# Two transformer layers: row copies in two parts, the weights' rounding unit on ScalarE, a later bias load, new instruction orders

**Trace summary.** One profiled execution on the slowest core, in us unless ns is written; L12 is line 12 of the kernel. 1 busy time (PEld: TensorE's weight loads), 2 busy tenths in 40 slices (PEclk: granted clock), 3 DMA queues, 4 the chain that ended last, 5 costly groups with the idle time before them and its releaser, 6 DMA issues.

```text
span 208.2 us, 4229 instructions; the slowest of 8 cores (202.5 to 208.2 us)
## 1 busy us (share of the span) xinstructions
PE 182.2 (88%) x1487; PEld 147.7 (71%) x1487; DVE 169.3 (81%) x355; ACT 97.0 (47%) x184; POOL 90.7 (44%) x134
## 2 busy tenths in 40 slices
...
GB/s 162 235 6 144 158 146 181 162 80 50 1 80 70 0 72 0 1 3 259 45 3 0 0 0 30 126 26 128 154 144 159 7 4 1 3 0 3 50 2 50
DMA packets 11860, 14.30 MB, mean 69 GB/s; under 512 B 1280, under 2 KB 10688, under 8 KB 11840
## 3 DMA queue, kind: packets, MB, share of 16 engines
...
## 4 chain that ended last, share of the span: by engine, by line
PE 47%; DVE 35%; issue 8%; DMA 4%; POOL 3%; ACT 0%; POOLq 0%; SPq 0%; DVEq 0%; ACTq 0%
PE ps L973 5%; DVE negm L1244 5%; PE ps L810 4%; DMA rows<-qk 4%; PE ps L881 4%; DVE q_inv L543 3%; PE ps L860 3%; DVE work L1154 3%; DVE work L557 3%; DVE q_neg L544 3%; PE ps L777 3%; PE ps L821 3%; PE ps L741 2%; PE ps L816 2%; PE ps L856 2%
## 5 line engine op out<-in xcount | busy, mean ns | idle before, releaser
L1244 DVE TENSOR_REDUCE negm<-ps 128x4 f32<-128x768 f32 (+4 forms) x40 | 39.4, 1002 | 11.5 <-PE ps L813 6.7
L1064 ACT ACTIVATE work<-ps 128x1024 f32<-128x1024 f32 (+3 forms) x40 | 32.2, 830 | 20.6 <-PE ps L852 10.1
L669 POOL TENSOR_TENSOR ln_rs<-ln_ve,neg_half 128x1 f32<-128x1 f32 x16 | 9.7, 608 | 57.7 <-DVE ln_ve L1150 57.5
L561 POOL TENSOR_TENSOR work<-work,q_scale 128x768 f32<-128x768 f32 (+4 forms) x18 | 17.4, 970 | 31.7 <-DVE work L558 31.5
L810 PE MATMUL ps<-rows 127*128 127x128 f32 (+3 forms) x64 | 19.9, 416 | 3.5 <-DMA rows<-qk 3.5
L741 PE MATMUL ps<-identb 128*128 128x512 bf16 x57 | 19.2, 467 | 2.2 <-POOLq L624 2.2
L848 PE MATMUL ps<-rows 128*128 128x256 f32 (+1 forms) x96 | 18.1, 315 | 2.5 <-DVE work L1294 1.0
L996 ACT ACTIVATE work<-ps 128x256 f32<-128x256 f32 (+2 forms) x30 | 12.9, 430 | 15.9 <-PE ps L881 10.4
L848 PEld LDWEIGHTS ps<-rows 128*128 128x128 f32 x96 | 14.3, 201 | 5.0 <-issue 2.3
L551 POOL TENSOR_TENSOR work<-work,q_inv 128x768 f32<-128x768 f32 (+4 forms) x18 | 17.3, 963 | 0.0
L881 PE MATMUL ps<-work 128*32 128x256 f32 (+3 forms) x352 | 17.2, 321 | 0.0
...
## 6 DMA issues: line engine op xcount, KB each, us to landing
...
```

The source lines that it names most:

```text
L561: return eng.tensor_tensor(blocks(dst), blocks(xn), per_block(q_scale[w], xn.shape[-1] // BLK), ALU.mult)
L1064: act.activation(dst, head_columns(s, n, heads)[:, :, skip:n], ACT.Exp, scale=HD ** -0.5)\
L1244: dve.tensor_reduce(dst, src, AX_X, ALU.max, negate=True).then_inc(sems["max_done"], 1)
```

**Starting point.**

- time, median of 3 runs: 210.21 us (208.57 to 211.09)
- profiled execution, time: 210.33 us
- its span, slowest core (core 0): 208.2 us (cores: 202.5 to 208.2)
- TensorE busy, matmul: 182.2 us, 88%
- VectorE busy: 169.3 us, 81%
- ScalarE busy: 97.0 us, 47%
- GpSimd busy: 90.7 us, 44%
- chain that ended last: PE 47%, DVE 35%, issue 8%, DMA 4%, POOL 3%

**Task.**

```python
x = x + _L0_attn_ref(_layernorm(x), gamma, beta, w_qkv)        # causal, 16 heads of 16
x = x + _L0_ffn_ref(_layernorm(x), w_gate, w_up, w_down)       # inputs, weights and hidden values in blockwise FP4
x = x + _L1_attn_ref(_layernorm(x), Wq, bq, Wk, bk, Wv, bv, Wo, bo)   # causal, window of 64
x = x + _L1_ffn_ref(_layernorm(x), w_gate, w_up, w_down)       # integer weights times 1/127

def fp4_quant_dequant(x):            # blocks of 16 along the last dim
    scale = jnp.maximum(jnp.max(jnp.abs(xb), axis=-1, keepdims=True) / 6.0, 1e-12)
    idx = jnp.searchsorted(_MID, jnp.abs(xb / scale))
    return _GRID[idx] * jnp.sign(xb) * scale      # grid 0, 0.5, 1, 1.5, 2, 3, 4, 6
```

**Patch.** The rounding unit of the weights (`wq`) becomes a step of ScalarE: the absolute value times 2^22 - 8, written to the buffer `raw`; the rounding on VectorE is then two instructions with that unit. (Inputs and hidden values, `xq` and `hq`, keep the bitwise form, so `q_exp` shrinks.) A `rows` step stands twice in the order of the DMA queue: first its high pass, then the other two. The biases are loaded in a step of their own, after the splits of the layer 1 weights. The causal masks of layer 0 are added after all heads of a job instead of after each bank. All five orders are new.

```diff
+ABS_SCALE = 2.0**22 - 8
...
     "ACT": """
-w0.0 w0.1 tp.0.0 tp.0.1 qk.0.0 qk.0.1 v.0 kpad.1.0 tp.1.0 tp.1.1 wt.0.0 wt.0.1 negmax.0.0 qpad.1.0 bload.0
-negmax.0.1 exp.0.0.0 wload.2 exp.0.0.1 qk.1.0 qk.1.1 bload.1 pv.0.0.1 qpad.1.1 wt.1.0 wt.1.1 negmax.0.2 negmax.0.3
...
+w0.0 w0.1 tp.0.1 tp.0.0 qk.0.0 v.0 wq.0.2 qk.0.1 qpad.1.0 tp.1.1 tp.1.0 wt.0.0 negmax.0.0 wt.0.1 kpad.1.0 wq.1.2
+exp.0.0.0 negmax.0.1 wload.2 qk.1.0 qpad.1.1 qk.1.1 negmax.0.2 bload.0 exp.0.0.1 wt.1.0 pv.0.0.1 wt.1.1 kpad.1.1
+wload.3 negmax.0.3 exp.0.1.0 wq.2.2 exp.0.1.1 exp.0.2.0 pv.0.1.1 bload.1 negmax.1.0 exp.0.2.1 exp.0.3.0 bsplit.0
+wt.2.0 wq.3.2 exp.0.3.1 wt.2.1 pv.0.2.1 negmax.1.1 wload.4 pv.0.3.1 bsplit.1 exp.1.0.0 exp.1.0.1 v.1 negmax.1.2
+wt.3.0 wt.3.1 biases.0 exp.1.0.2 exp.1.0.3 wq.4.2 wload.5 pv.1.0.3 exp.1.1.0 exp.1.1.1 exp.1.1.2 tpF.1.0 exp.1.1.3
...
     "SP": """
-xload.0 wload.0 xload.1 wload.1 rows.0.0 rows.0.1 rows.0.2 rows.0.3 negmax.0.0 negmax.0.1 rows.1.0 rows.1.1
-negmax.0.2 rows.1.2 negmax.0.3 negmax.1.0 negmax.1.1 rows.1.3 negmax.1.2 negmax.1.3 rows.2.0 rows.2.1 negmax.2.0
...
+xload.0 wload.0 xload.1 wload.1 rows.0.0 rows.0.0 rows.0.1 rows.0.1 rows.0.2 rows.0.2 negmax.0.0 rows.0.3 rows.0.3
+negmax.0.1 rows.1.0 rows.1.0 rows.1.1 negmax.0.2 negmax.0.3 rows.1.1 rows.1.2 negmax.1.0 rows.1.2 rows.1.3 rows.1.3
...
+        def round_by(link, xn, unit_of):
+            v = nc.vector
+            link(v.scalar_tensor_tensor(xn, unit_of, ROUND_C, xn, ALU.max, ALU.add))
+            return v.scalar_tensor_tensor(xn, unit_of, ROUND_C, xn, ALU.max, ALU.subtract)
...
-                    for n, (of_q, of_k) in enumerate(PASSES):
+                    for n in (1, 2) if step in begun else (0,):
+                        of_q, of_k = PASSES[n]
...
-                            if m % per_bank == per_bank - 1:
-                                last = pe.matmul(cols[:, m + 1 - per_bank:m + 1, n - P:n], identb[:, :],
-                                                 repeated(mask_q, per_bank), start=False, stop=True, skip_group_check=True)
...
+                    if a == 0:
+                        for m in range(0, len(heads), per_bank):
+                            last = pe.matmul(cols[:, m:m + per_bank, n - P:n], identb[:, :], repeated(mask_q, per_bank),
+                                             start=False, stop=True, skip_group_check=True)
...
                 elif kind == "bload":
-                    if i == 0:
-                        act.dma_start(biases[:, :], d["biases"]).then_inc(prep_small, 16)
...
+                elif kind == "biases":
+                    act.dma_start(biases[:, :], d["biases"]).then_inc(sems["biases_in"], 16)
+                elif kind == "wq":
+                    act.wait_ge(*at("wq2", ("wq", i, 1)))
+                    act.wait_ge(*at("wt_lo", ("wt", i - 2, 1)))
+                    w, tiles = piece(i)
+                    act.activation(wt_raw[i % 2][:, 0:w.shape[-1]], w, ACT.Abs, scale=ABS_SCALE).then_inc(sems["wq_unit"], 1)
...
-                elif kind == "wq" and step[2] == 2:
-                    dve.wait_ge(*at("wq2", ("wq", i, 1)))
-                    if rounded:
-                        dve.wait_ge(*rounded)
-                    rounded = at("wq3", step)
+                elif kind == "wq" and step[2] == 3:
+                    dve.wait_ge(*at("wq_unit", ("wq", i, 2)))
                     w, tiles = piece(i)
-                    quant_round(ch.link, w).then_inc(sems["wq3"], 1)
+                    round_by(ch.link, w, wt_raw[i % 2][:, 0:w.shape[-1]]).then_inc(sems["wq3"], 1)
```

More of the change, by code:

```diff
@@ L131 @@
     "PE": """
[L132 to L156, removed]
+warm.10@0 tp.0.1@0 warm.1@1 tp.0.0@7 warm.13@1 qk.0.0@4 v.0@2 qk.0.1@1 warm.9@3 tp.1.1@5 max.0.0.0@6 max.0.0.1@1
@@ new lines @@
+warm.1@3 tp.1.0@3 warm.4@0 wt.0.0@0 wt.0.1@6 negmax.0.0@3 max.0.1.0@7 qk.1.0@0 max.0.1.1@4 exp.0.0.0@6 warm.2@1
+negmax.0.1@1 max.0.2.0@5 exp.0.0.1@2 max.0.2.1@3 qk.1.1@7 negmax.0.2@3 max.0.3.0@5 max.0.3.1@0 wt.1.0@3 pv.0.0.0@4
+pv.0.0.1 wt.1.1@5 out.0.0@6 negmax.0.3@7 max.1.0.0@2 max.1.0.1@4 exp.0.1.0@0 max.1.0.2@2 max.1.0.3@6 exp.0.1.1@4
+exp.0.2.0@1 warm.1@5 pv.0.1.0@7 pv.0.1.1 negmax.1.0@3 exp.0.2.1@6 exp.0.3.0@1 out.0.1@5 max.1.1.0@6 max.1.1.1@3
+max.1.1.2@1 wt.2.0@6 wt.2.1@7 max.1.1.3@4 exp.0.3.1@0 pv.0.2.0@6 pv.0.2.1 negmax.1.1@3 max.1.2.0@0 out.0.2@2
@@ new lines @@
+max.1.2.1@3 max.1.2.2@5 pv.0.3.0@7 pv.0.3.1 exp.1.0.0@0 out.0.3@7 max.1.2.3@3 exp.1.0.1@5 v.1@7 wt.3.0@5 wt.3.1@1
+negmax.1.2@6 max.1.3.0@3 exp.1.0.2@6 exp.1.0.3@0 pv.1.0.0@5 max.1.3.1@3 pv.1.0.1 pv.1.0.2 pv.1.0.3 exp.1.1.0@1
+exp.1.1.1@6 exp.1.1.2@4 out.1.0@2 max.1.3.2@0 pv.1.1.0@6 pv.1.1.1 pv.1.1.2 tpF.1.0@7 exp.1.1.3@2 exp.1.2.0@3
+max.1.3.3@0 pv.1.1.3 wt.4.0@3 u.1.0@4 u.1.1@2 out.1.1@7 negmax.1.3@0 wt.4.1@1 pv.1.2.0@5 tpF.1.1@6 exp.1.2.1@2
+exp.1.2.2@0 exp.1.2.3@4 u.1.2@6 u.1.3@3 exp.1.3.0@1 pv.1.2.1 pv.1.2.2 pv.1.2.3 exp.1.3.1@1 out.1.2@7 exp.1.3.2@5
@@ new lines @@
+exp.1.3.3@2 wt.5.0@7 pv.1.3.0@5 pv.1.3.1 pv.1.3.2 pv.1.3.3 warm.2@0 out.1.3@5 wt.5.1@6 warm.4@0 hT.1.0@1 warm.7@0
+dn.1.0@4 hT.1.1@2 warm.6@0 dn.1.1 warm.3@0 tpF.2.0@7 warm.2@0 hT.1.2@3 u.2.0@1 u.2.1@4 dn.1.2@3 tpF.2.1@1 hT.1.3@2
+warm.6@0 dn.1.3 u.2.2@0 u.2.3@6 hT.2.0@3 tp.2.1@1 tp.2.0@5 warm.7@4 qk.2.0@0 qk.2.1@3 dn.2.0@5 hT.2.1@0 v.2@7 dn.2.1
+hT.2.2@4 max.2.0.0@2 max.2.0.1@0 dn.2.2@5 hT.2.3@6 negmax.2.0@4 max.2.1.0@2 max.2.1.1@0 dn.2.3 negmax.2.1@3
+exp.2.0.0@0 exp.2.0.1@5 max.2.2.0@2 tp.3.0@0 tp.3.1@7 max.2.2.1@5 pv.2.0.0@1 pv.2.0.1 qk.3.0@4 out.2.0@1 exp.2.1.0@2
@@ new lines @@
+exp.2.1.1@6 negmax.2.2@5 max.2.3.0@0 max.2.3.1@2 qk.3.1@4 pv.2.1.0@3 pv.2.1.1 negmax.2.3@2 max.3.0.0@5 max.3.0.1@0
+exp.2.2.0@2 exp.2.2.1@5 out.2.1@4 negmax.3.0@7 max.3.1.0@0 max.3.1.1@2 pv.2.2.0@7 pv.2.2.1 exp.2.3.0@5 negmax.3.1@0
+max.3.2.0@1 exp.2.3.1@3 max.3.2.1@5 exp.3.0.0@1 out.2.2@0 exp.3.0.1@3 negmax.3.2@7 max.3.3.0@1 max.3.3.1@5
+pv.2.3.0@4 pv.2.3.1 exp.3.1.0@1 out.2.3@5 exp.3.1.1@3 tpO.2.0@0 tpO.2.1@2 v.3@7 wo.2.0@1 negmax.3.3@0 wo.2.1@5
+pv.3.0.1@6 pv.3.0.2 pv.3.0.3 exp.3.2.0@1 exp.3.2.1@6 out.3.0@5 tpF.3.1@2 pv.3.1.1@1 pv.3.1.2 pv.3.1.3 exp.3.3.0@6
@@ L157 @@
+out.3.1@5 tpF.3.0@1 exp.3.3.1@3 pv.3.2.1@0 pv.3.2.2 pv.3.2.3 c.3.0@2 out.3.2@5 c.3.1@3 pv.3.3.1@7 pv.3.3.2 pv.3.3.3
+c.3.2@2 out.3.3@6 c.3.3@3 dc.3.0@5 tpO.3.0@1 tpO.3.1@0 c.3.4@7 wo.3.0@6 wo.3.1@4 c.3.5@2 dc.3.1 dc.3.2 dc.3.3
+warm.4@3 tpF.4.0@2 tpF.4.1@4 dc.3.4 dc.3.5 c.4.0@7 c.4.1@0 c.4.2@5 warm.4@3 c.4.3@0 c.4.4@1 dc.4.0@5 c.4.5@6 dc.4.1
+dc.4.2 dc.4.3 warm.2@3 dc.4.4 warm.1@3 dc.4.5
 """,
     "ACT": """
-w0.0 w0.1 tp.0.0 tp.0.1 qk.0.0 qk.0.1 v.0 kpad.1.0 tp.1.0 tp.1.1 wt.0.0 wt.0.1 negmax.0.0 qpad.1.0 bload.0
@@ L170 @@
-c.3.3 tpO.3.0 tpO.3.1 c.3.4 h1.3.3 c.3.5 h1.3.4 h1.3.5 tpF.4.0 tpF.4.1 c.4.0 c.4.1 h1.4.0 c.4.2 h1.4.1 h1.4.2 c.4.3
-c.4.4 h1.4.3 c.4.5 h1.4.4 h1.4.5
+w0.0 w0.1 tp.0.1 tp.0.0 qk.0.0 v.0 wq.0.2 qk.0.1 qpad.1.0 tp.1.1 tp.1.0 wt.0.0 negmax.0.0 wt.0.1 kpad.1.0 wq.1.2
+exp.0.0.0 negmax.0.1 wload.2 qk.1.0 qpad.1.1 qk.1.1 negmax.0.2 bload.0 exp.0.0.1 wt.1.0 pv.0.0.1 wt.1.1 kpad.1.1
+wload.3 negmax.0.3 exp.0.1.0 wq.2.2 exp.0.1.1 exp.0.2.0 pv.0.1.1 bload.1 negmax.1.0 exp.0.2.1 exp.0.3.0 bsplit.0
+wt.2.0 wq.3.2 exp.0.3.1 wt.2.1 pv.0.2.1 negmax.1.1 wload.4 pv.0.3.1 bsplit.1 exp.1.0.0 exp.1.0.1 v.1 negmax.1.2
@@ new lines @@
+wt.3.0 wt.3.1 biases.0 exp.1.0.2 exp.1.0.3 wq.4.2 wload.5 pv.1.0.3 exp.1.1.0 exp.1.1.1 exp.1.1.2 tpF.1.0 exp.1.1.3
+exp.1.2.0 wt.4.0 pv.1.1.3 u.1.0 u.1.1 negmax.1.3 wt.4.1 wq.5.2 tpF.1.1 exp.1.2.1 exp.1.2.2 exp.1.2.3 u.1.2 exp.1.3.0
+u.1.3 pv.1.2.3 exp.1.3.1 exp.1.3.2 exp.1.3.3 pv.1.3.3 wt.5.0 wt.5.1 hT.1.0 hT.1.1 tpF.2.0 hT.1.2 u.2.0 u.2.1 hT.1.3
+tpF.2.1 u.2.2 hT.2.0 u.2.3 tp.2.1 tp.2.0 qk.2.0 qk.2.1 hT.2.1 hT.2.2 hT.2.3 negmax.2.0 negmax.2.1 exp.2.0.0
+exp.2.0.1 tp.3.0 tp.3.1 pv.2.0.1 qk.3.0 exp.2.1.0 exp.2.1.1 negmax.2.2 qk.3.1 pv.2.1.1 negmax.2.3 exp.2.2.0
@@ L172 @@
+exp.2.2.1 negmax.3.0 exp.2.3.0 exp.2.3.1 negmax.3.1 pv.2.2.1 exp.3.0.0 exp.3.0.1 pv.2.3.1 exp.3.1.0 negmax.3.2
+tpO.2.0 exp.3.1.1 tpO.2.1 negmax.3.3 pv.3.0.3 exp.3.2.0 exp.3.2.1 pv.3.1.3 tpF.3.1 tpF.3.0 exp.3.3.0 exp.3.3.1
+pv.3.2.3 c.3.0 c.3.1 h1.3.0 pv.3.3.3 h1.3.1 c.3.2 c.3.3 h1.3.2 tpO.3.0 tpO.3.1 h1.3.3 c.3.4 c.3.5 h1.3.4 h1.3.5
+tpF.4.0 tpF.4.1 c.4.0 c.4.1 h1.4.0 c.4.2 h1.4.1 h1.4.2 c.4.3 c.4.4 h1.4.3 c.4.5 h1.4.4 h1.4.5
 """,
     "DVE": """
-kpad.0.0 kpad.0.1 ln.0.0.0 ln.0.1.0 vpad.0 ln.0.1.1 ln.0.0.1 w0.0 tp.0.0 tp.0.1 w0.1 tp.0.0 tp.0.1 ln.1.0.0 wq.0.0
@@ L175 @@
[L175 to L188, removed]
+vpad.0 kpad.0.0 ln.0.1.0 ln.0.0.0 ln.0.1.1 ln.0.0.1 tp.0.1 w0.0 tp.0.0 w0.1 tp.0.1 tp.0.0 ln.1.1.0 wq.0.0 ln.1.1.1
@@ new lines @@
+qk.0.0 kpad.0.1 ln.1.0.0 qk.0.1 wq.0.3 ln.1.0.1 max.0.0.0 max.0.0.1 wq.1.0 max.0.1.0 max.0.1.1 wq.1.3 max.0.2.0
+max.0.2.1 qk.1.0 qk.1.1 max.0.3.0 max.0.3.1 wq.2.0 out.0.0 max.1.0.0 max.1.0.1 max.1.0.2 max.1.0.3 wq.2.3 wq.3.0
+out.0.1 max.1.1.0 max.1.1.1 max.1.1.2 max.1.1.3 wq.3.3 out.0.2 max.1.2.0 max.1.2.1 max.1.2.2 out.0.3 max.1.2.3
```

(29 more changed lines are left out.)

43 lines of the change are left out of this document (23 added, 20 removed).

**After the run.** The edit saved 4.0% of the run time.

| | before | after |
|---|---|---|
| median of the runs | 210.4 us (208.57 to 211.09, 4 runs) | 201.72 us (201.53 to 201.96, 4 runs) |
| ratio, 95% interval | | 0.9601 (0.9539 to 0.9663) |
| spans of the eight cores | 202.5 to 208.2 us | 196.1 to 200.2 us |

The change makes the kernel faster by 4.0%, or 8.4 us of 210.4; the forecast was 206.8 us with a range from 203.0. Executions in which the cores of one die show a much lower clock than the others, and the time is some per cent longer, are left out of all comparisons here.

A forecast was written before the change was run, and what follows sets the result against it. The prediction took the chain of waits to run through VectorE almost without a break from about 56 to 95 us. Sum: 210.2 - 1.6 + 0.5 - 1.8 - 0.5 = 206.8 us, range 203.0 to 210.6.

The forecast's parts named there:

- The new orders: New instruction orders of all five engines: held worth another 0.5 us of gain, an estimate.
- Three units on the chain: Rounding units leaving VectorE's stretch of the chain (0.44, 0.62, 0.56 us): 1.6 us gain; the earlier three counted nothing.
- a unit that comes late: Weight pieces cross one engine more, ScalarE, so a rounding unit may come late: 0.5 us charged as a loss.
- the rival by which it would stand 1 us at each of six: ScalarE reaches units behind waiting exponentials, VectorE stands; long copy still 5 us: about 213 us; slower by over 1%: 0.14.
- The long row copy: Row copy VectorE awaits at 35.67 us: moved loads should cut 5.12 towards 2.59 us; 1.8 us gain counted.
- The copies' two parts: Row copies split in two parts, mostly still issued back to back: counted as nothing by themselves.

**Why the prediction was wrong.**

The direction was right, the size was not: forecast 3.6 us, measured 8.4 us, with the time below the range. The main cause is VectorE's time until the end of layer 0, the end of the second feed-forward unit (140.3 us before, 133.2 after, medians of the cores): its busy time fell by 5.3 us and its idle time by 1.8; the rest of the kernel gave 1.0 us. The change takes work from VectorE, and in the new orders the freed time doesn't become idle. Neither half does it alone: the unit on ScalarE in the old orders gave 0.7 us (ratio 0.9968), the new orders without it 3.6 us (0.9828), all together 8.4 us (0.9601).

- **The new orders, counted as 0.5 us: this step failed most.** Alone they gave 3.6 us by the time (2.1 us by the median core of the traces). The low parts of the second side's queries and keys are ready 4.4 us sooner in the finished kernel (3.3 of it with the orders alone: the copy issued at 33.2 us against 36.5), and later feed-forward work of the first side stands in the second side's attention, where VectorE then works 34.4 us instead of 31.7 and the next stage is 7.5 us shorter. The prediction read the lists as a repacking with a small bonus and didn't ask where VectorE stood idle: 9.3 us of the first 60 before.
- **Three units on the chain, 1.6 us, the other three nothing: too little.** With the unit put back on VectorE in the changed kernel the time rose by 3.1 us, for 3.7 us of instructions. In the medians of the traces the rise is 3.6 us, and 2.4 of them stand ahead of the end of the first side's attention, where the prediction counted nothing. In the old orders the count was too high instead: 0.7 us, since VectorE's idle time there rose by as much as its work fell (until the end of the second side's attention, 10.6 to 15.9 us).
- **0.5 us for a unit that comes late: near.** VectorE waits 0.3 us for ScalarE's units; the rival by which it would stand 1 us at each of six doesn't happen. (By the prediction's own terms that rival adds up to 210.2 - 1.6 + 6 - 0.5 = 214.1 us, not about 213.)
- **The long row copy falls from 5.12 towards 2.59 us, counted as 1.8 us: wrong in what the change does to it.** The copy stands 6.27 us on the chain after the change. Other loads do lengthen it: in the old orders with the unit moved, moving the second half of the attention weights and the biases took 7.58 us down to 2.49 and 6.3 us off the time, to 203.6 us. But in the change the first weight half stands beside the copy instead (issued at 31.68 us on core 0, the copies at 31.73 and 32.33). With all three loads put back to their early places the changed kernel took 199.3 to 200.3 us, no slower. The forecast took a true contention for a gain that this change doesn't make.
- **The copies' two parts, counted as nothing: not separated.** Two-part copies, late biases and regrouped masks together make 1.7 us between the orders alone and the changed kernel with the unit put back (207.14 and 205.44 us). With only the copies' parts and the biases put back in the changed kernel, the time was 202.54 us, 0.8 us above the change's, which the intervals can't tell from nothing; the masks weren't tried by themselves.
- **TensorE's clock, not in the sum at all.** The granted clock was 0.977 over the span before and 0.990 after (medians of the cores). The cores with the highest clock differ by 6.4 us (202.5 at 0.987 before, 196.1 at 1.000 after), the medians of all by 8.1, so by an estimate from these four numbers about 1.7 us go with the clock. They are no further gain but lie within the times above. The new order's filler products, 89 instead of 57, were not tried by themselves.

What stays open: why the new orders bear the early loads (the copies take nearly as long to land, 5.1 us against the change's 5.4, medians), which of the many moved steps give the 3.6 us, and how much of them is filler and clock.
